# Attention's sixteen quads written out instead of looped, and two stores moved from GpSimd to SyncE

## What was changed

The loop over rounds goes: `body` now calls `turn` for quads 1 to 15 with constants, so each engine's program holds all sixteen quads. In the projection phase GpSimd no longer issues the two stores of the last batch row's third parts; SyncE issues them, after its other stores.

```diff
@@ project_phase, GpSimd
                 nc.gpsimd.tensor_tensor(part(u, 2), rest[:, u % 2, :], part(u, 1), ALU.subtract).then_inc(part3, 1)
-                if u % 4 >= 2:
+                if u % 4 >= 2 and u // 4 < B - 1:
                     pool.wait_ge(part3, u + 1)
                     pool.dma_start(part_rows(u % 2, u // 4, 2), parts[:, (2 * (u // 4) + u % 2) % SLOT, 2, :]).then_inc(third_stored[u // 4][u % 2], 16)
@@ project_phase, SyncE, after the loop over b
+            for which in range(2):
+                sp.wait_ge(part3, 4 * (B - 1) + 2 + which + 1)
+                sp.dma_start(part_rows(which, B - 1, 2), parts[:, (2 * (B - 1) + which) % SLOT, 2, :]).then_inc(third_stored[B - 1][which], 16)
             for which in range(2):
                 sp.wait_ge(third_stored[0][which], 16)
             sp.wait_ge(stacks, 16 * M_LOADS)
@@ attention_phase
-        def body(engine, turn):
+        def body(turn):
             turn(Quad(0, 0), True, False)
-            rounds = (B * QUADS - 2) // SLOTS
-            with engine.Fori(0, rounds) as i:
-                for c in range(SLOTS):
-                    turn(Quad(i, c + 1), True, True)
-            for n in range(rounds * SLOTS + 1, B * QUADS):
+            for n in range(1, B * QUADS):
                 turn(Quad((n - 1) // SLOTS, (n - 1) % SLOTS + 1), n < B * QUADS - 1, True)
@@ each of the five engines
-            body(pe, turn)
+            body(turn)
```

More of the change, by code:

```diff
@@ L1578, in _ @@
             act.sem_inc(o_evicted, 1)
-            body(act, turn)
+            body(turn)
         @block.vector
@@ L1635, in turn @@
                     drain(("out", 0, 1), q, q.bank(local), q.ring(local))
-            body(dve, turn)
+            body(turn)
         @block.sync
@@ L1654, in turn @@
                     rows(q, 1, 0, q.ring(order.index(("rows", 1, 0))))
-            body(sp, turn)
+            body(turn)
         @block.gpsimd
@@ L1677, in _ @@
                     pool.wait_ge(third_stored[b][which], 16)
-            body(pool, turn)
+            body(turn)
 def output_phase(nc, m, Y):
```

## What the kernel has to compute

```python
def _L0_attn_ref(x, Wq, bq, Wk, bk, Wv, bv, Wp, bp):
    B, T, C = x.shape          # 4, 1024, 128
    H = HEADS                  # 16
    Dh = C // H                # 8
    scale = Dh ** (-0.5)
    q = split_heads(_binlinear(x, Wq, bq))
    k = split_heads(_binlinear(x, Wk, bk))
    v = split_heads(_binlinear(x, Wv, bv))
    att = jnp.einsum('bhtd,bhsd->bhts', q, k) * scale
    att = jax.nn.softmax(att, axis=-1)
    y = jnp.einsum('bhts,bhsd->bhtd', att, v)
    y = y.transpose(0, 2, 1, 3).reshape(B, T, C)
    return _binlinear(y, Wp, bp)

x = x + 0.5 * _L0_ffn_ref(_layernorm(x), ...)
x = x + _L0_attn_ref(_layernorm(x), ...)
x = x + 0.5 * _L0_ffn_ref(_layernorm(x), ...)
```

## Baseline

| | us |
|---|---|
| median of 3 runs | 2416.65 (2415.31 to 2418.84) |
| the profiled execution, its own time | 2424.09 |
| its span | 2422.3 |
| TensorE busy | 2272.3 (94%) |
| VectorE busy | 1804.6 (75%) |
| ScalarE busy | 1503.2 (62%) |
| GpSimd busy | 768.7 (32%) |
| mean granted clock | 0.969 |
| first max tile of attention (L1491) starts at | 867.88 |
| first score tile (L1513) starts at | 901.57 |
| output phase (L1700) starts at | 1622.71 |

### Its profile

How to read it: one execution, slowest core, us unless ns; L and a number is a source line. 1 busy time by engine, 2 the same in 40 slices (tenths; PEclk the granted TensorE clock), 3 DMA queues, 4 the chain that set the end, 5 groups by cost and what they waited for, 6 DMA issues and landing times. The chain is left out here.

```text
span 2422.3 us, 49222 instructions
## 1 busy us (share of the span) xinstructions
PE 2272.3 (94%) x17324; PEld 1076.9 (44%) x17324; DVE 1804.6 (75%) x2550; ACT 1503.2 (62%) x1989; POOL 768.7 (32%) x692
## 2 busy tenths in 40 slices
PE   5999999999998879999999999997999999999997
PEld 2555555555555312222222222223555555555554
DVE  4767767777775489989989899934777777777774
ACT  3566666666665416767767677775656656656654
POOL 3433334434432351112112212003444344344340
PEclk8999999999999859999989999998999999999999
DMA  5121121121120160211211211001112112112111
GB/s 142 43 49 35 39 48 35 40 49 35 39 48 14 57 138 8 52 30 38 50 31 35 46 38 36 23 1 40 43 42 47 33 42 48 34 42 47 34 40 37
DMA packets 156712, 104.53 MB, mean 43 GB/s; under 512 B 105286, under 2 KB 132208, under 8 KB 154288
## 3 DMA queue, kind: packets, MB, share of 16 engines
q1 hardware_dynamic: 122032, 72.32, 13.0%
q0 software_dynamic: 32656, 29.30, 5.6%
q10 hardware_dynamic: 1904, 1.31, 0.2%
HBM read 34.68 MB, written 8.65 MB: 18 GB/s over the span
## 5 line engine op out<-in xcount | busy, mean ns | idle before, releaser
L1589 DVE TENSOR_REDUCE att_neg_half<-psum 128x1 f32<-128x512 f32 x1024 | 655.1, 684 | 41.8 <-PE psum L1491 39.8
L1564 ACT ACTIVATE xs<-psum 128x1024 f32<-128x1024 f32 x512 | 496.2, 1022 | 247.7 <-PE psum L1513 245.9
L1061 POOL TENSOR_TENSOR f_rot<-f_rot 128x1024 f32<-128x1024 f32 x128 | 302.2, 2361 | 559.0 <-DVE f_rot L915 559.0
L910 DVE TENSOR_TENSOR f_rot<-psum,tab 128x1024 f32<-128x1024 f32 x128 | 156.8, 1225 | 271.0 <-ACT f_sq L757 201.2
L1073 POOL TENSOR_TENSOR f_rot<-f_rot,f_rnorm 128x1024 f32<-128x1024 f32 x128 | 243.4, 1901 | 283.9 <-ACT f_rnorm L774 283.9
L541 PE MATMUL psum<-wqkv,f_hT 128*128 128x512 f32 (+1 forms) x512 | 254.8, 622 | 32.1 <-DMA f_hT<-xs 16.7
L1513 PE MATMUL psum<-Q,K 96*128 96x512 bf16 x1024 | 273.9, 390 | 11.6 <-issue 10.9
L1524 PE MATMUL psum<-xs 128*9 128x512 f32 x2048 | 274.1, 608 | 0.6 <-ACT xs L1564 0.6
L1491 PE MATMUL psum<-Km,Qm 32*128 32x512 bf16 x704 | 167.8, 411 | 12.3 <-PEq L118 10.2
L787 ACT ACTIVATE f_rot<-f_rot 128x1024 f32<-128x1024 f32 x128 | 135.3, 1057 | 70.5 <-DVE f_rot L930 69.9
L915 DVE TENSOR_TENSOR f_rot<-psum,tab 128x512 f32<-128x512 f32 x256 | 163.7, 681 | 0.0
(11 more groups left out here) (149 smaller groups left out, 3725.4 us busy)
## 6 DMA issues: line engine op xcount, KB each, us to landing
f_v_mix<-f_v_cur SPq DMA_DIRECT2D x256, 130.0 KB, 2.3
f_qkT<-f_qkT SPq DMA_DIRECT2D x128, 128.0 KB, 2.2
Q<-qk_parts POOLq DMA_DIRECT2D x16, 576.0 KB, 2.3
K<-qk_parts POOLq DMA_DIRECT2D x48, 192.0 KB, 9.2
f_hT<-xs SPq DMA_DIRECT2D x128, 64.0 KB, 2.1
qk_parts<-parts SPq DMA_DIRECT2D x16, 256.0 KB, 4.7
Qm<-qk_parts POOLq DMA_DIRECT2D x40, 64.0 KB, 2.3
Km<-qk_parts POOLq DMA_DIRECT2D x80, 32.0 KB, 2.4
```

Source lines behind the costliest of these rows:

```text
L910: nc.vector.tensor_tensor(rot[b][:, :].rearrange("p (q h d) -> p q h d", q=2, h=FH), qk, one, ALU.mult)
L1061: nc.gpsimd.tensor_tensor(rot[b][:, :], rot[b][:, :], rot2[b % 2][:, :], ALU.add).then_inc(add_done, 1)
L1564: nc.scalar.activation(probs_of(u % 2, 2 * e, 2).rearrange("p (a n) -> p a n", a=2), e_slot(e), ACT.Exp, scale=float(DH) ** -0.5).then_inc ...
L1589: last = nc.vector.tensor_reduce(neg_half[:, q.slot(ahead), row, kc:kc + 1], bank[:, :], AX.X, ALU.max, negate=True)
```

## Measured

New time over old: 0.9887, so faster.

| | before | after |
|---|---|---|
| median | 2417.74 us (2415.31 to 2425.77, 4 runs) | 2390.88 us (2387.31 to 2394.07, 4 runs) |
| ratio | 1 | 0.9887, 95% interval 0.9872 to 0.9902 |
| the profiled execution, its own time | 2424.09 us | 2390.61 us |
| its span | 2422.3 us | 2388.8 us |
| mean granted clock | 0.969 | 0.977 |

The kernel is faster by about 27 us, 1.1%. The profiled execution of before was some 6 us above its kernel's median, so the two spans differ by more, 33.5 us. They divide as follows, by four events in the timelines: the end of the PSUM memset that is VectorE's last work of the projection, the first max tile, the first output tile, and the end.

A forecast was written before the change was run, and what follows sets the result against it. The prediction took VectorE to set attention's pace and the end. From 2416.65 us it took 23 us for the loop's ways back and 4.5 us for the join, giving 2389.1 us; it predicted 2389 us, range 2383 to 2398.

The forecast's parts named there:

- The main cause: Attention's three ways back to the loop's start: removing them returns 22.9 us of lost VectorE work, taken as 23 us.
- The step that was wrong in its reason, not in its sum: At attention's loop return, TensorE idles 3.59 us on its own issue, its clock falls and VectorE starves: 22.9 us in all.
- The longer code: Attention's nine added quads of straight code on each engine are fed as fast as they run, at no cost.
- the way in which the time could have ended at 2458 us: Rival in attention: late-fed code pauses TensorE 7.6 us in each of nine added quads; slower by over 0.2% had chance 0.03.
- The join: Between projection and attention: GpSimd, freed of its two last stores, joins earlier, worth up to 5.5 us, taken as 4.5.

## Looking back

### Why the prediction was right

The change took attention's loop away on every engine and moved two stores from GpSimd to SyncE. Predicted were 2389 us with a range of 2383 to 2398; measured were 2390.88 us, ratio 0.9887 (0.9872 to 0.9902).

**The main cause.** The loop was gone back to three times, and each time cost 7.7 us: between equal marks the looping kernel took 458.64 us for 20 half quads of attention where the written-out one takes 435.4. That is 23.2 us, and the kernel with the loop removed but the stores left on GpSimd took 2397.54 us against 2417.92 (by the ratio 22 us less, interval 18 to 27). The prediction's term was 23 us, from VectorE's missing work in three windows. That it came so close is in part luck: the term came from a single execution, and in another looping kernel, with only the stores moved, the same three ways back cost 21.3 us, with the clock low for less time behind them (means of 0.90, 0.90 and 0.97 in the 50 us around them, against 0.93, 0.86 and 0.93).

**What a way back is made of.** TensorE's closing branch took 3.4 to 3.8 us when taken and 76 ns when not, and the loop's first instruction on VectorE came 2.8 to 2.9 us after its branch. In each of the three pauses one piece of code started on each of the two instruction queues. With a hint that names the branch, TensorE's pause fell to 1.6 to 2.1 us and VectorE's gap to 0.5 us, and no piece of the larger kind started during TensorE's branch any more. This speaks for the fetch of the code at the loop's start as about half of TensorE's pause and some 2.3 us of VectorE's; no run shows it directly, and what is left of TensorE's stays open. ScalarE, GpSimd and SyncE paused for 0.2 to 0.3 us, and where TensorE and VectorE were written out and these three looped, no code was fetched while ScalarE's or SyncE's branch was taken; why they paused for so much less was not shown. The pause isn't the whole loss. TensorE's clock went from 1.00 to 0.50 for a while behind it, in the kernel before at least from 1085 to 1091, from 1222 to 1234 and from 1362 to 1367 us. TensorE was busy throughout, and VectorE waited for tiles (3.54, 6.00 and 2.02 us of work in these 6, 12 and 5 us). In the hinted kernel a pause of 1.60 us without a fall of the clock lost 2.1 us, and pauses of 1.91 and 2.10 us with one lost 6.4 and 6.6 us. How long the clock stays low isn't set by the pause's length alone: in the looping kernel with the stores moved, a pause of 3.59 us at a mean clock of 0.97 lost only 5.2 us.

**The step that was wrong in its reason, not in its sum.** The prediction had TensorE alone pause and VectorE starve behind it. With TensorE's program alone written out the kernel took 2400.56 us, against 2412.98 us with all engines looping: 12.4 us. VectorE's own way back, 2.8 to 3.0 us, lay hidden under TensorE's 3.4 to 3.9 us and came out as soon as that was gone: alone it still cost 8.9 us over the three ways back. With VectorE's program written out as well, and three engines still looping, the kernel took 2391.97 us, the same as the whole change. The sum was right because it was taken from VectorE's missing work and not from TensorE's idle time: a difference in the work of the engine that sets the pace holds whatever caused it, hidden pauses included.

**The longer code.** The prediction took from the first quad, which was straight code already, that nine more cost nothing. VectorE was busy 68.1 to 68.5 of 70 us throughout the added quads and the clock stayed at 1.00, so the way in which the time could have ended at 2458 us, a pause in every added quad, did not occur.

**The join.** The prediction gave the two stores 4.5 us of a possible 5.5. The join shrank from 6.70 to 1.81 us in the two traces, 4.9 us, and with the stores moved alone the kernel took 2412.98 us against 2417.92, a ratio of 0.9975 (0.9962 to 0.9989), or 3 to 9 us. The reason given, GpSimd must finish the stores it has just issued, is shown as far as this: its DRAIN at the end of the block took 6.19 us with them and 1.78 us without, of which 1.2 us is its last subtraction. What it waits for stays open. Two stores with 1/32 of the bytes gave a DRAIN of 5.89 us, so it isn't the amount of data; but in all three traces with such stores the DRAIN ended 0.4 us after the last of them had landed, 5.5 to 5.8 us after its issue, which speaks for the landing without proving it. Of the 1.81 us that are left of the join, some 1.2 us are now SyncE's, which gets to the barrier at 858.0 us, 1.4 us behind GpSimd.

### What to carry to other kernels

Where a loop's body is long, as here with three quads and some 137 us a round, look at the sequencers' branch rows and at the gap behind them on every engine, not at the one engine that the waits name: two pauses at the same moment hide one another, and taking away one gives back only a part (12.4 of some 22 us here). Price such a hole by what the pace-setting engine lacks in a window against an undisturbed one, since that takes in the clock's fall as well (6.4 us lost with a pause of 1.91 us here, 2.1 us with one of 1.60 us and no fall). And before a barrier, let GpSimd's last transfer be issued by another engine if that one is free: here the join took 6.4 us with last stores of 8 KB, as with those of 256 KB on GpSimd (6.4 and 6.7 us), and 1.05 and 1.81 us with these on SyncE.

### What the runs showed of the hardware

- A taken branch back over three quads of code stopped TensorE for 3.4 to 3.9 us and VectorE for 2.8 to 3.0 us, with one piece of code started on each of the two instruction queues in every pause of the two looping kernels without a hint; ScalarE, GpSimd and SyncE stopped for 0.2 to 0.3 us.
- With a hint at the head of the body TensorE's pause was 1.6 to 2.1 us instead of 3.5 to 3.9 with the stores alone, and VectorE's 0.5 us instead of 2.8 to 3.0. Of the pauses that were left, the one of 1.60 us went by without a fall of the clock (1.00) and lost 2.1 us, the one of 1.91 us went with a fall (a mean of 0.90 over 50 us) and lost 6.4 us; yet one of 3.59 us in another kernel lost 5.2 us.
- GpSimd's DRAIN took 5.9 to 6.2 us when a store had just been issued, whether 1024 or 32 columns wide, and 1.8 us when its last one was 5 us old. It ended 0.4 us after that store had landed: 5.5 and 5.8 us after the issue at 1024 columns, 5.5 us at 32.
- Attention's steady part repeats closely: two kernels with the same attention code took 544.25 and 544.24 us for the same 25 half quads, while its first 70 us differed by up to 2.7 us of VectorE work from kernel to kernel with the moment at which the clock rose (means of 0.65 to 0.71).
